# Causal masks of an attention: one full-tile matmul ahead of the scores, or two corner matmuls behind them

**Trace summary.** How to read it: one execution, slowest core, us unless ns; L and a number is a source line. 1 busy time by engine, 2 the same in 40 slices (tenths; PEclk the granted TensorE clock), 3 DMA queues, 4 the chain that set the end, 5 groups by cost and what they waited for, 6 DMA issues and landing times. The chain is left out here.

```text
span 1816.6 us, 34599 instructions
## 1 busy us (share of the span) xinstructions
PE 1327.8 (73%) x10630; PEld 864.4 (48%) x10630; DVE 1126.7 (62%) x4074; ACT 708.8 (39%) x1370; POOL 876.2 (48%) x1148
## 2 busy tenths in 40 slices
PE   3349938999999984994328992777787877867990
PEld 2249923444444443994217871333333333335880
DVE  6632246878888653224884555877778787744556
ACT  1112225766666551221002221565555555522220
POOL 5745534345555322554774673435343444334770
PEclk9999966989999896997558995788778788868995
DMA  9312215534000001222216871000000000006874
GB/s 301 99 51 70 71 52 145 127 95 103 22 26 13 11 15 34 71 70 77 83 50 195 235 207 52 12 13 19 18 17 17 18 6 13 10 17 183 237 218 145
DMA packets 105370, 146.31 MB, mean 81 GB/s; under 512 B 14192, under 2 KB 84336, under 8 KB 105264
## 3 DMA queue, kind: packets, MB, share of 16 engines
q1 hardware_dynamic: 85824, 107.07, 21.5%
q0 software_dynamic: 17408, 35.82, 5.7%
q10 hardware_dynamic: 2032, 2.10, 0.4%
HBM read 80.53 MB, written 64.40 MB: 80 GB/s over the span
## 5 line engine op out<-in xcount | busy, mean ns | idle before, releaser
L1388 ACT ACTIVATE a_PT<-a_psE 128x512 f32<-128x512 f32 (+1 forms) x512 | 274.8, 545 | 239.8 <-PE a_psE L1568 235.2
L1072 DVE TENSOR_REDUCE a_mx<-a_psS 128x2 f32<-128x512 f32 (+1 forms) x512 | 307.9, 617 | 22.5 <-PE a_psS L1531 21.5
L1531 PE MATMUL a_psS<-a_KT,a_QT 54*128 54x256 bf16 (+1 forms) x1024 | 198.4, 295 | 70.0 <-DVE a_mx L1072 58.0
L1568 PE MATMUL a_psE<-a_QM,a_KT 56*128 56x256 bf16 (+1 forms) x1024 | 201.2, 292 | 2.1 <-ACT a_QM L1371 0.8
L2009 POOL DMA_INDIRECT slots_y<-e_y,e_ids x160 | 155.3, 971 | 46.6 <-issue 24.4
L1592 PE MATMUL a_psV<-a_PT,a_vx 128*32 128x256 f32 (+1 forms) x2048 | 171.6, 411 | 0.0
L1930 PE MATMUL e_psH<-e_rowsT,e_w 128*128 128x256 f32 x640 | 160.0, 394 | 5.8 <-DMA e_w<-in_pack 4.3
L1531 PEld LDWEIGHTS a_psS<-a_KT,a_QT 54*128 54x128 bf16 x1024 | 59.6, 98 | 197.5 <-issue 111.3
L1844 POOL DMA_INDIRECT slots_y<-e_y,e_ids x128 | 124.2, 970 | 48.3 <-POOL e_ids L1842 28.8
L1961 ACT ACTIVATE e_sg<-e_psH,e_w 128x256 f32<-128x256 f32 x160 | 67.2, 471 | 187.0 <-PE e_psH L1930 185.0
L1808 ACT ACTIVATE e_hT<-e_psH 128x1024 f32<-128x1024 f32 x64 | 65.5, 1024 | 181.3 <-PE e_psH L1780 181.3
(11 more groups left out here) (344 smaller groups left out, 3041.6 us busy)
## 6 DMA issues: line engine op xcount, KB each, us to landing
e_w<-in_pack SPq DMA_DIRECT2D x80, 450.0 KB, 3.7
slots_x<-tail SPq DMA_DIRECT2D x8, 2193.0 KB
e_rows<-slots_x SPq DMA_DIRECT2D x80, 129.0 KB, 2.4
e_rows<-spans_x SPq DMA_DIRECT2D x64, 129.0 KB, 2.1
a_got<-slots_y SPq DMA_DIRECT2D x32, 256.0 KB, 2.8
t_got<-slots_y SPq DMA_DIRECT2D x32, 256.0 KB, 2.8
slots_y<-e_y,e_ids POOLq DMA_INDIRECT x288, 2.2
spans_x<-tail SPq DMA_DIRECT2D x4, 1032.0 KB, 16.0
```

Of the source, the lines that this page charges most:

```text
L1072: nc.vector.tensor_reduce(mx[u][:, t, 4 * g + r:4 * g + r + 3:2], psS[c % 2][:, :, 0:cols], AX, ALU.max).then_inc(s_max, 1)
L1388: nc.scalar.activation(PT[:, c % 4, :, q0:SEQ], psE[c % 2][:, :, q0:SEQ], ACT.Exp).then_inc(s_e, 1)
L1531: ins = nc.tensor.matmul(psS[c % 2][:, hh, 0:cols], QT[u][64 * r:64 * r + MAXR, k, t * P:(t + 1) * P], KT[u][64 * r:64 * r + MAXR, k, 0:co ...
L1568: ins = nc.tensor.matmul(psE[c % 2][:, hh, q0:SEQ], KT[u][64 * r:64 * r + MAXR + 2, k, kt * P:(kt + 1) * P], QM[64 * r:64 * r + MAXR + 2, ...
```

**Starting point.**

| what | value |
|---|---|
| median of 3 runs | 1817.94 us |
| profiled execution, its own time | 1818.7 us |
| its span in the profile | 1816.6 us |
| TensorE busy | 1327.8 us (73%) |
| VectorE busy | 1126.7 us (62%) |
| ScalarE busy | 708.8 us (39%) |
| GpSimd busy | 876.2 us (48%) |
| mean granted TensorE clock | 0.839 |

**Task.**

```python
scores = jnp.einsum('bhqd,bhkd->bhqk', q_rot, k_rot) / jnp.float32(math.sqrt(dh))
d_mat = jnp.abs(i[:, None] - i[None, :])
decay_bias = -(d_mat[None, :, :] / xi[:, None, None]) * e_g[:, None, None]
scores = scores + decay_bias[None]
causal = jnp.tril(jnp.ones((n, n), dtype=bool))
scores = jnp.where(causal[None, None], scores, jnp.float32(-jnp.inf))
attn = jax.nn.softmax(scores, axis=-1)
out = jnp.einsum('bhqk,bhkd->bhqd', attn, v)
out = jnp.transpose(out, (0, 2, 1, 3)).reshape(b, n, d)
return out @ Wo.T
```

**Patch.** The forbidden part of a diagonal tile of 128 is split: its upper right quarter of 64x64 is wholly forbidden, and the two quarters on the diagonal are half forbidden. The wholly forbidden quarter is now expressed by two more rows of the operands (`FAR`): on the side of the queries an indicator (query below 64, query below 192), on the side of the keys -1e30 from the matching key on. So the scores' contraction goes from 54 to 56 rows, that of the transposed scores from 56 to 58. The two half forbidden quarters are added by two matmuls of 64 rows, 64 weight columns and 128 moving columns (two heads by 64), at TensorE's positions (0, 0) and (64, 64), after the scores of the unit instead of before them; the second of them signals that the unit is done. The setup of the stage writes the indicator rows once, with 16 small copies.

```diff
-PROD, DECAY, MAXR = 0, 48, 54
+PROD, DECAY, FAR, MAXR = 0, 48, 54, 56
+HALF = P // 2
...
-            masks = sb("masks", [P, 2, P], BF16)
+            masks = sb("masks", [P, 2, HALF], BF16)
...
+                    for u in range(2):
+                        for t in range(TPB):
+                            for w in range(2):
+                                for n in range(2):
+                                    col = FAR0 + 4 * t + 2 * w + n
+                                    nc.vector.tensor_copy(ext[u][:, t, w, :, FAR + n],
+                                                          par[:, col:col + 1].to_broadcast([P, HEADS]))
...
+            def near_mask(ps, first, n):
+
+                for i in range(2):
+                    rows = slice(HALF * i, HALF * (i + 1))
+                    last = nc.tensor.matmul(
+                        ps[rows, :, first + HALF * i:first + HALF * (i + 1)], identb[rows, rows],
+                        masks[rows, n, :].unsqueeze(1).to_broadcast([HALF, 2, HALF]), start=False, stop=True,
+                        skip_group_check=True, tile_position=(HALF * i, HALF * i))
+                return last
+
+            def scores_close(c):
                 if causal:
-                    nc.tensor.matmul(psS[c % 2][:, :, t * P:(t + 1) * P], identb[:, :],
-                                     masks[:, 0, :].unsqueeze(1).to_broadcast([P, 2, P]), start=True, stop=False,
-                                     skip_group_check=True)
+                    near_mask(psS[c % 2], unit_b(c)[0] * P, 0).then_inc(s_S, 1)
...
-                    KT[u][64 * r:64 * r + MAXR, k, 0:cols], start=not causal, stop=True, skip_group_check=True)
-                if hh == 1:
+                    KT[u][64 * r:64 * r + MAXR, k, 0:cols], start=not causal or hh == 0, stop=not causal, skip_group_check=True)
+                if hh == 1 and not causal:
                     ins.then_inc(s_S, 1)
...
+            def e_close(c):
                 if causal:
-                    nc.tensor.matmul(psE[c % 2][:, :, kt * P:(kt + 1) * P], identb[:, :],
-                                     masks[:, 1, :].unsqueeze(1).to_broadcast([P, 2, P]), start=True, stop=False,
-                                     skip_group_check=True)
+                    near_mask(psE[c % 2], unit_c(c)[2] * P, 1).then_inc(s_E, 1)
...
                         if has(s - 1) and n < UNITS - 1:
                             e(v, n + 1, hh)
+                    if has(s) and n < UNITS - 2:
+                        scores_close(n + 2)
+                    if has(s - 1) and n < UNITS - 1:
+                        e_close(n + 1)
...
-    return np.concatenate([ang, pos, above * MASKED, above.T * MASKED], 1).astype(np.float32)
+    near = above[:HALF, :HALF]
+    far = []
+    for t in range(TPB):
+        at = np.arange(P)[:, None] + P * t
+        far += [at < HALF, at < P + HALF, (at >= HALF) * MASKED, (at >= P + HALF) * MASKED]
+    return np.concatenate([ang, pos, *far, np.tile(near * MASKED, (2, 1)), np.tile(near.T * MASKED, (2, 1))],
+                          1).astype(np.float32)
```

More of the change, by code:

```diff
@@ L65 @@
 POS0 = ANG0 + 4 * TPB
-MASK0 = POS0 + TPB
+FAR0 = POS0 + TPB
+MASK0 = FAR0 + 4 * TPB
 TWO_PI = 6.283185307179586
@@ L1259, in setup @@
                         nc.vector.tensor_copy(cosn[:, n, :, 1, :], src)
-                    nc.vector.tensor_copy(masks[:, :, :].rearrange("p a b -> p (a b)"), par[:, MASK0:MASK0 + 2 * P])
+                    nc.vector.tensor_copy(masks[:, :, :].rearrange("p a b -> p (a b)"), par[:, MASK0:MASK0 + 2 * HALF])
                     dve.wait_ge(s_means, 1)
@@ L1569, in e @@
                     psE[c % 2][:, hh, q0:SEQ], KT[u][64 * r:64 * r + MAXR + 2, k, kt * P:(kt + 1) * P],
-                    QM[64 * r:64 * r + MAXR + 2, k, q0:SEQ], start=not causal, stop=True, skip_group_check=True)
-                if hh == 1:
+                    QM[64 * r:64 * r + MAXR + 2, k, q0:SEQ], start=not causal or hh == 0, stop=not causal, skip_group_check=True)
+                if hh == 1 and not causal:
                     ins.then_inc(s_E, 1)
@@ L1656, in step @@
                             scores(u, c, hh)
+                    for c in range(2):
+                        scores_close(c)
                 if has(s - 3):
@@ L1662, in step @@
                         e(v, 0, hh)
+                    e_close(0)
                 for n in range(UNITS):
```

**After the run.** Run time went up by 2.0%.

The changed kernel takes 1854.55 us (median of 10 runs) against 1818.69 us: 1.0205 times the time before, with a 95% interval of 1.0173 to 1.0238. It is slower by 36 us. The profiled execution took 1850.88 us, its span is 1849.1 us, and the mean granted clock of TensorE fell from 0.839 to 0.813.

The account below looks back on a forecast made before the run. The prediction took the first attention as bound by TensorE, with VectorE close behind. Of 51 us less TensorE work it counted 27 us as time, less 3 us for setup copies: net 24 us, giving 1794 us, range 1766 to 1818.

Parts of the forecast that it names:

- A shorter TensorE round should pull both along: First attention: VectorE's idle 7.4 us in 40 is mostly waits for TensorE, so both speed up until VectorE limits.
- three reasons to count half of the saving: VectorE can give back only 7.4 us in 40, its last copies delay TensorE, and the clock may drop.
- the 27 us that were to be gained: First attention: the time expected from TensorE's 51 us less work, before 3 us for setup copies.
- One switch of 0.09 stays: 0.43 us: One round: score pairs 0.23 us, corners 0.11, one shape switch 0.09; 0.20 us less than 0.63.
- Over 256 rounds TensorE was to lose 51 us of work: First attention: 0.20 us less per round, over 16 batches of 16 rounds.
- I count about half of it as time: First attention: of TensorE's 51 us less work, 27 us were expected to shorten the kernel.
- The 16 new copies of the setup were to add 3 us: Setup of the stage: 16 copies at 0.20 us each, like those beside them, add 3 us.
- The forecast way to slower: Every corner matmul exposes a 0.09 us weight load; round 0.79 us, 0.16 more, time about 1860 us; slower had chance 0.14.

**Why the prediction was wrong.**

The main cause: with lighter work for TensorE (64x64 corner masks in place of full 128x128 masks), its granted clock fell to 1.2 GHz at the end of every step of the first attention, from the step at 375 us on, and stayed there for about 10 us, so a step (one pass of the loop, 16 rounds) took 27.3 us instead of 23.9. This is shown, not only argued: six full-size dummy matmuls put into TensorE's wait in each step (with a wait for the buffer that they write) kept the clock at 1.00 in the middle of the stage and brought the changed kernel from 1854.55 to 1815.16 us. The kernel before, with the same dummies, took 1812.31 us, against 1818.33 without.

- **"A shorter TensorE round should pull both along", TensorE and VectorE.** This is the step that failed first: it counts durations at a clock of 1.00 and takes away the very work that held it. The prediction named a lower clock in half a sentence, as one of three reasons to count half of the saving, and gave it no price of its own; it cost 39 us, more than the 27 us that were to be gained. The kernel before already showed the risk: its clock fell now and then (0.57 in a window of 4 us at 424 us), after the wait for VectorE at a step's end. The wait did not get longer (1.3 us before, 1.4 us after); the work around it got lighter. The Trainium skill, "TensorE: Matmul & The Clock Gate", What's actually happening, has it that the throttled state is the default and activity releases it. The runs agree in direction: the clock was 0.98 with full masks (mean of 440 to 600 us), 0.82 with corners, 0.81 with no mask matmuls at all, and 1.00 with dummy work added. But from 436 to 444 us of the changed kernel TensorE's row is busy 8.00 of 8.00 us at a clock of 0.50, so the profile's busy row alone does not tell when the clock comes back.
- **"One switch of 0.09 stays: 0.43 us" for a round (a unit of scores and one of transposed scores with their masks).** It is 0.55 us against 0.63 with full masks. Going from the scores' shape (64 rows by 128) to the corners' (64x64) and back costs 0.09 us each way, so two switches stay, and the corners take 0.03 us more than forecast. The gain per round is 0.08 us, not 0.20.
- **Over 256 rounds TensorE was to lose 51 us of work.** A third switch, which the sum left out, took most of the rest back: a round that follows work of shape 128x128 now starts 0.09 us later (0.74 us after the start of the same projection instead of 0.65). With the dummies and the clock at 1.00 in both, TensorE's busy time fell by 0.43 us a step; over 16 steps this makes an estimate of 7 us.
- **"I count about half of it as time."** Also too much. At the full clock a step took 23.3 us with corners and 23.4 with full masks: of the 0.43 us, under 0.1 arrived. With no mask matmuls and the clock held by eight dummies, 3.9 us of TensorE's time went and 1.0 us of the step; most of the rest became waits for VectorE's maxima. So at the full clock a busy share of 93% for TensorE did not mean that all of its work was the limit; by these waits, VectorE took over after a small part of the saving.
- **The 16 new copies of the setup were to add 3 us.** They take 1.24 us: the duration of one is 0.20 us, but they start 0.08 us apart. It was the length of a row that was summed, not the distance of starts.
- **The forecast way to slower, 1860 us by a weight load exposed at every corner,** named nearly the right time for the wrong reason, which is luck: at the full clock no round grew.
- **The order is innocent.** Full masks moved behind the scores, with the unit's signal on the mask as after the change, took 1812.58 us, the same as before within the interval of 0.9962 to 1.0037 for the ratio.

What stays open: what it is in the lighter work that the clock responds to; and whether the 0.09 us of a switch is a drain or a weight load that is not hidden. Corners ahead of the scores were not tried. Why the clock mostly held in the changed kernel's step from 351 to 376 us, and not later, was not looked into.

**What to carry to other kernels.**

Before taking work off TensorE in a stage with a granted clock near 1.00, look in short windows for places where the clock already dips; there the work may be what holds the clock, and taking it away can cost more than it gave (here 36 us lost for 0.08 us saved per round). To learn what a TensorE saving is worth, compare both kernels at the same clock, by filling a wait with dummy matmuls, and read the step's length, not the busy share. Sum short instructions by the distance of their starts. Count a switch (0.09 us here) for every change of tile shape along TensorE's whole order, also between a round and the work ahead of it.

**What the runs showed of the hardware that was not expected.**

- Adding work shortened the time: six matmuls of 128x512 per step took the changed kernel down by 39 us, from 1854.55 to 1815.16.
- A gap of 1.4 us alone does not decide the clock: the same gap was followed by 1.00 through the step in most steps with full masks, and by 0.50 for about 10 us in every step with corners from 375 us on.
- Removing every mask matmul left the time where full masks had it (1820.22 against 1818.33 us), with the clock at 0.81 in place of 0.98.
